# Half-steps, half weighings and division in token form in the first attention of a fused layer

**Profiler page.** The page is one execution under the profiler, slowest core; times in us unless marked ns, Lnnn a source line. Parts: engine busy times, 40 slices in busy tenths (PEclk is TensorE's granted clock), DMA queues, the critical chain, the costliest instruction groups (busy, mean ns, idle before and its releaser), DMA issues. The chain is left out here.

```text
span 303.0 us, 5018 instructions; the slowest of 8 cores (299.8 to 303.0 us)
## 1 busy us (share of the span) xinstructions
PE 284.2 (94%) x1849; PEld 209.5 (69%) x1849; DVE 186.6 (62%) x434; ACT 161.6 (53%) x383; POOL 127.9 (42%) x96
## 2 busy tenths in 40 slices
PE   8999898989998999999988998997999999999995
PEld 6645433333446787877876775696987997998884
DVE  3158966776486565433697137737789448657673
ACT  3554756766751432225676153354974686584830
POOL 4126639500036330000375538063479659857300
PEclk9999968999999999999989998799999999999999
DMA  7993230000000960000000009223000000000002
GB/s 190 243 261 98 74 138 3 1 1 3 1 0 9 291 223 2 0 0 2 0 1 2 2 8 333 77 77 133 2 0 2 0 3 3 0 0 2 0 3 69
DMA packets 5576, 17.11 MB, mean 56 GB/s; under 512 B 544, under 2 KB 2336, under 8 KB 5168
## 3 DMA queue, kind: packets, MB, share of 16 engines
q1 hardware_dynamic: 5120, 13.64, 15.8%
q0 software_dynamic: 432, 3.15, 3.0%
HBM read 16.23 MB, written 0.52 MB: 55 GB/s over the span
## 5 line engine op out<-in xcount | busy, mean ns | idle before, releaser
L1037 DVE TENSOR_REDUCE mtok<-ps 128x1 f32<-128x512 f32 x64 | 40.6, 684 | 11.9 <-PE ps L618 11.4
L423 ACT ACTIVATE p_t<-ps 128x1024 f32<-128x1024 f32 x32 | 32.1, 1023 | 16.8 <-PE ps L646 16.8
L618 PE MATMUL ps<-stack_k,stack_q 64*128 64x512 f32 x64 | 26.3, 479 | 3.9 <-DVE mtok L1037 3.5
L1564 ACT ACTIVATE p<-ps,fneg 128x129 f32<-128x129 f32 x64 | 22.7, 375 | 7.5 <-DVE fneg L2001 7.5
L1485 POOL TENSOR_TENSOR p<-p,frec 128x1032 f32<-128x1032 f32 x7 | 13.4, 1911 | 25.0 <-DVE frec L2009 25.0
L646 PE MATMUL ps<-stack_q,stack_k 64*128 64x512 f32 x64 | 20.8, 462 | 0.6 <-ACT stack_k L401 0.6
L618 PEld LDWEIGHTS ps<-stack_k,stack_q 64*128 64x128 f32 x64 | 10.8, 194 | 14.9 <-issue 12.2
L1474 POOL TENSOR_TENSOR w_lo<-raw_second,w_hi 128x1024 fp32r<-128x1024 f32 x6 | 14.4, 2406 | 12.2 <-ACT w_hi L1512 12.2
L1682 PE MATMUL ps<-xg_hi,w_hi 128*128 128x256 f32 (+1 forms) x64 | 18.3, 286 | 0.1
L1951 DVE SCALAR_TENSOR_TENSOR not_after<-ps,logits,mask_b 128x512 bf16<-128x512 f32 (+3 forms) x32 | 15.5, 541 | 4.7 <-PE ps L1659 4.7
L659 PE MATMUL ps<-p_t,va 128*32 128x512 f32 x128 | 18.0, 636 | 0.0
(11 more groups left out here) (321 smaller groups left out, 831.3 us busy)
## 6 DMA issues: line engine op xcount, KB each, us to landing
mlp_raw<-in_wm POOLq DMA_DIRECT2D x3, 1024.0 KB, 5.8
raw_first<-in_ws SPq DMA_DIRECT2D x6, 512.0 KB, 5.5
raw_second<-in_ws SPq DMA_DIRECT2D x6, 512.0 KB, 4.3
wall<-in_wc SPq DMA_DIRECT2D x1, 2312.0 KB, 15.8
wa<-in_wa SPq DMA_DIRECT2D x2, 512.0 KB, 7.3
wb_raw<-in_wb SPq DMA_DIRECT2D x1, 896.0 KB, 12.6
x<-in_x SPq DMA_DIRECT2D x1, 512.0 KB, 3.8
out<-x SPq DMA_DIRECT2D x4, 128.0 KB, 1.8
```

The costliest lines, as they stand in the source:

```text
L423: act.activation(p_t[:, step % 2, 2 * b:2 * b + 2, :], halves(bank(exp_banks(step, b), 2)), ACT.Exp, scale=0.25)\
L618: pe.matmul(bank(score_bank(u)), stack_q[rows, pair, c * P:(c + 1) * P], stack_k[rows, pair, :], start=True, stop=True).then_inc(s["s_ps"], 1)
L1037: dve.tensor_reduce(mtok[:, c, column:column + 1], bank(score_bank(u)), AX, ALU.max).then_inc(s["smax"], 1)
L1564: act.activation(p[:, u // 2, h, :], bank(2 * (u % 2) + a // 2)[:, (a % 2) * S1:(a % 2 + 1) * S1], ACT.Exp, bias=fneg[:, c:c + 1], accum_o ...
```

**Starting point.**

| What | Value |
|---|---|
| TensorE busy | 284.2 us, 94% of the span |
| VectorE busy | 186.6 us, 62% |
| ScalarE busy | 161.6 us, 53% |
| Granted TensorE clock, mean of the core | 0.972 |
| Maxima on VectorE (L1037) | 64 of 684 ns |
| Exponentials of the loop on ScalarE (L423) | 32 of 1023 ns, with 16.8 us idle before them |
| Combining even and odd heads, last pair (L1055) | 0.73 us at 91.02 us |
| Copy of the reciprocals, last pair (L1069) | 0.57 us at 91.95 us |
| Routing weights on TensorE (L706) | 0.97 us at 95.82 us |
| The last six weighings start at | 76.15, 79.02, 81.26, 83.58, 86.31 and 88.36 us |

**Computes.**

```python
# per core: x (512, 256), 16 heads of 16; the change acts on this first block
def _attention(x, Wq, Wk, Wv, Wo):
    attn = jnp.einsum('blhd,bmhd->bhlm', q, k) / scale
    p = jax.nn.softmax(attn, axis=-1)
    o = jnp.einsum('bhlm,bmhd->blhd', p, v).reshape(B, L, D)
    return o @ Wo.T
def _swiglu(x, gate_w, hid_w, out_w):
    return jax.nn.silu(x @ gate_w.T) * (x @ hid_w.T) @ out_w.T
x = x + _attention(_tc_rmsnorm(x, t, g1w, g1b, b1w, b1b), Wq, Wk, Wv, Wo)
x = x + _swiglu(_tc_rmsnorm(x, t, g2w, g2b, b2w, b2b), gate_w, hid_w, out_w)
# after it: a local and a linear attention (4 and 12 heads), a quaternion
# rotation of the features, and a routed attention whose routing weights are
# the rotation's table times w_qr and w_kvr
```

**Modification.** The loop is issued in 32 half-steps of one exponential each. The scores of half-step h+2 are issued ahead of the weighing of an earlier step, which is cut into halves of the query tokens. Each group's heads are transposed to token form, where numerator and denominator lie in the same row; VectorE divides there (`shares`), and the quotients are transposed back once for each pair of groups. The last group ends by halves of the tokens. `keep_warm` products are added ahead of the scores in the second half of the lead and ahead of the loop, and taken from the tail behind the loop, where only two stay. The first two gate and hidden blocks are computed together. The computation of the rotation tables and the routing constants on VectorE moves from the loop's end into the first blocks of the feed-forward, the routing weights into the linear attention's projections. Two of the four selection strips are made on VectorE.

```diff
-            rec_rows = hn_a[:, 0:2, :].rearrange("p t (k n) -> p (t k) n", n=P)
+            shares_tok = hn_a[:, :, :].rearrange("p (o t) (k n) -> p o (t k) n", o=2, n=P)
...
+        LEAD_FILL, FILL = 12, 6
...
+            def exps(h):
+                step, b = h // 2, h % 2
+                act.wait_ge(s["st_ps"], 2 * h + 2)
                 if step >= 2 and b == 0:
                     act.wait_ge(s["pv_done"], step - 1)
-                act.activation(p_t[:, step % 2, 2 * b:2 * b + 2, :], halves(bank(exp_banks(step, b), 2)), ACT.Exp, scale=0.25)\
+                act.activation(p_t[:, step % 2, 2 * b:2 * b + 2, :], halves(bank(exp_banks(h), 2)), ACT.Exp, scale=0.25)\
                     .then_inc(s["exp_done"], 1)
...
-            for strip in range(4):
+            for strip in (0, 2):
...
-            for step in range(STEPS):
-                g, kt = step // NT, step % NT
-                exps(step, 0)
-                if kt == 2 and g + 1 < NG - 1:
-                    maxima_row(g + 1)
-                exps(step, 1)
-                if kt == 0 and 0 < g < NG - 1:
-                    heads_out(g - 1)
-            heads_out(NG - 1)
+            for h in range(2 * STEPS):
+                exps(h)
+                if h in (3, 11):
+                    maxima_row(h // 8 + 1)
+                if h in (9, 17):
+                    heads_out(h // 8 - 1)
+            last_heads_out()
+            shares_back(0)
+            shares_back(1)
...
+                if filled:
+                    keep_warm(1, score_bank(u))
                 pe.matmul(bank(score_bank(u)), stack_q[rows, pair, c * P:(c + 1) * P], stack_k[rows, pair, :],
                           start=True, stop=True).then_inc(s["s_ps"], 1)
...
-            def scores_less_max(step, j):
-
+            def scores_less_max(h):
+
+                step, b = h // 2, h % 2
                 g, kt = step // NT, step % NT
-                if kt == 0 and j == 0:
+                if kt == 0 and b == 0:
                     pe.wait_ge(s["mrow_back"], 32 * (g + 1))
-                h, b = 4 * g + j, j // 2
-                if j % 2 == 0:
-                    need(pe, "exp_done", 2 * step + b - 1)
-                if step == 0 and j == 0:
-                    pe.wait_ge(s["stack_ready"], 2 * NPAIR)
-                    pe.wait_ge(s["va_ready"], 4)
-                if step == 0 and b:
+                need(pe, "exp_done", h - 1)
+                if h == 1:
                     pe.wait_ge(s["smax"], LEAD)
-                rows = slice(64 * (h % 2), 64 * (h % 2) + 64)
-                pe.matmul(bank(exp_banks(step, b) + j % 2), stack_k[rows, h // 2, kt * P:(kt + 1) * P],
-                          stack_q[rows, h // 2, :], start=True, stop=True).then_inc(s["st_ps"], 1)
-
-            def weigh(step):
+                pair = 2 * g + b
+                for e in range(2):
+                    rows = slice(64 * e, 64 * e + 64)
+                    pe.matmul(bank(exp_banks(h) + e), stack_k[rows, pair, kt * P:(kt + 1) * P],
+                              stack_q[rows, pair, :], start=True, stop=True).then_inc(s["st_ps"], 1)
+
+            def weigh(step, half):
 
                 g, kt = step // NT, step % NT
                 pe.wait_ge(s["exp_done"], 2 * step + 2)
-                if step == 0:
-                    pe.wait_ge(s["va_ready"], 4)
-                if kt == 0 and g:
-
+                if kt == 0 and g and half == 0:
                     pe.wait_ge(s["osb_ready"], g)
+                if step == STEPS - NT and half:
+                    pe.wait_ge(s["smax"], UNITS)
+                cols = half_cols(half)
                 for j in range(4):
-                    last = pe.matmul(bank(6)[STRIP * j:STRIP * (j + 1), :],
-                                     va[:, kt, 4 * g + j, :], p_t[:, step % 2, j, :],
-                                     start=(kt == 0), stop=(kt == NT - 1))
-                last.then_inc(s["pv_done"], 1)
-
-            def turned_heads(g):
-
-                pe.wait_ge(s["osb_ready"], g + 1)
-                if g == 0:
-                    pe.wait_ge(s["mrow_ready"], NG - 1)
-                if g == 2:
-                    pe.wait_ge(s["smax"], UNITS)
+                    last = pe.matmul(bank(weigh_bank(g, half))[STRIP * j:STRIP * (j + 1), cols],
+                                     va[:, kt, 4 * g + j, :], p_t[:, step % 2, j, cols],
+                                     start=(kt == 0 and (half == 0 or g == NG - 1)), stop=(kt == NT - 1),
+                                     skip_group_check=True)
+                if half or step == STEPS - 1:
+                    last.then_inc(s["pv_done"], 1)
+
+            def turned_heads(g, tiles=range(NT)):
+
+                half = tiles[0] // 2
+                if half:
+                    pe.wait_ge(s["last_osb"], 1)
                 else:
-                    need(pe, "den_read", g)
-                if g == 3:
-                    pe.wait_ge(s["oT_ready"], 1)
-                for k in range(NT):
-                    last = pe.transpose(bank(DEN_BANKS[g])[:, k * P:(k + 1) * P], osb[:, g % 2, k * P:(k + 1) * P], ident)
+                    pe.wait_ge(s["osb_ready"], g + 1)
+                    if g == 0:
+                        pe.wait_ge(s["mrow_ready"], NG - 1)
+                    need(pe, "shares_done", g)
+                for k in tiles:
+                    last = pe.transpose(bank(den_bank(g, half))[:, k * P:(k + 1) * P], osb[:, g % 2, k * P:(k + 1) * P], ident)
                 last.then_inc(s["den_ps"], 1)
 
-            def spread(pair):
-
-                pe.wait_ge(s["rspread_ready"], pair + 1)
-                for k in range(NT):
-                    last = pe.transpose(bank(7)[:, k * P:(k + 1) * P], rec_rows[:, k, :], ident)
-                last.then_inc(s["spread_ps"], 1)
+            def shares_back(pair, tiles=range(NT)):
+
+                half = tiles[0] // 2
+                if pair == 0:
+                    pe.wait_ge(s["mrow_ready"], NG)
+                pe.wait_ge(s["shares_done"], 2 + 2 * pair + half)
+                for k in tiles:
+                    last = pe.transpose(bank(BACK_BANKS[pair][half])[:, k * P:(k + 1) * P], shares_tok[:, pair, k, :], ident)
+                last.then_inc(s["turned_back"], 1)
...
+            def first_gate_hidden():
+
+                pe.wait_ge(s["mlp_lo"], 3)
+                for k in range(ND):
+                    pe.wait_ge(s["hTb_high"], k + 1)
+                    for m in range(2):
+                        for part in gate_parts(m):
+                            high_products(*part, k)
+                pe.wait_ge(s["hTb_low"], ND)
+                for m in range(2):
+                    gate, hidden = gate_parts(m)
                     low_products(*gate).then_inc(s["gate_ps"], 1)
                     low_products(*hidden).then_inc(s["hid_ps"], 1)
...
-                    scores(u)
+                    scores(u, LEAD_FILL <= u)
                 for stage, which in stages:
                     stage(which)
-            for step in range(STEPS):
-                g, kt = step // NT, step % NT
-                units = units_in(step)
-                for j in range(4):
-                    scores_less_max(step, j)
-                    if units:
-                        scores(units[j])
-                    if kt == 2 and j == 1 and g + 1 < NG:
-                        maxima(g + 1)
-                    if step in (11, 12) and j == 1:
-                        keep_warm(1, 1)
-                if step:
-                    weigh(step - 1)
-                if step in (9, 11, 13):
-                    turned_heads((step - 9) // 2)
-                if step == 12:
-                    spread(0)
-                if step >= 14:
-                    output_a(0, range(2 * step - 28, 2 * step - 26))
-            weigh(STEPS - 1)
+            pe.wait_ge(s["stack_ready"], 2 * NPAIR)
+            pe.wait_ge(s["va_ready"], 4)
+            keep_warm(FILL, 4)
+            for h in range(2):
+                scores_less_max(h)
+                scores(LEAD + 2 * h)
+                scores(LEAD + 2 * h + 1)
+            for h in range(2 * STEPS):
+                if h + 2 < 2 * STEPS:
+                    scores_less_max(h + 2)
+                for u in (LEAD + 2 * h + 4, LEAD + 2 * h + 5):
+                    if u < UNITS:
+                        scores(u)
+                if h in (2, 10, 18):
+                    maxima(h // 8 + 1)
+                if h % 2:
+                    weigh(h // 2, 0)
+                elif h:
+                    weigh(h // 2 - 1, 1)
+                if h in (19, 21, 26):
+                    turned_heads(h // 2 - 9 if h < 26 else 2)
+                if h == 23:
+                    shares_back(0)
+                if h in (28, 30):
+                    output_a(0, [h // 2 - 14])
+            weigh(STEPS - 1, 1)
+            output_a(0, [2])
+            turned_heads(NG - 1, range(0, 2))
+            output_a(0, [3])
```

(194 more changed lines are left out.)

14 lines of the change are left out of this document (4 added, 10 removed).

**After the run.** The edit cost 1.1% of the run time.

The changed kernel takes 308.45 us (median of 5 runs) against 305.48 us before: the ratio is 1.0114, 95% interval 1.0069 to 1.0158, so it is slower by 1.1%. The forecast was 299.4 us, between 295.0 and 303.5. The span of the profiled execution went from 303.0 to 306.7 us on the slowest core.

A forecast was written before the change was run, and what follows sets the result against it. No engine is full where the change acts: VectorE and TensorE wait for each other. Terms 2.4 + 0.5 + 1.1 + 2.8 + 0.5 - 1.2 = 6.1 us, all on the path, give 299.4 us, between 295.0 and 303.5.

The forecast's parts named there:

- the price of the fillers: Ahead of the first attention's loop: the six fillers there cost 0.3 us; no cost was given for those in the lead.
- hold up the clock at the loop's start: Stretch 36.50 to 48.10, granted clock 0.71: fillers in the lead should keep the clock up, 1.4 us back.
- The loop: First attention: half-steps cut ten steps with maxima from 3.39 to about 3.15 us, 2.4 us less; last six give 0.5 us.
- The tail: Last weighing to first gate product: token-form division and halves give 2.8 us, paired gate blocks and fewer fillers 0.5 us.
- The moved work: Routing weights (0.97 us) enter TensorE-bound work, rotations may hold the feed-forward's VectorE once: minus 1.2 us.
- The way to slower: Feed-forward: 17 fewer tail fillers halve the clock while half weighings eat the loop's gain; about 307 us; slower given 0.12.

**Why the prediction was wrong.**

**The main cause.** The twelve `keep_warm` products put ahead of scores in the lead, and the six ahead of the loop, lie on the path and make the stretch from the first scores to the loop's first product 23.7 us instead of 16.6 us. With all 18 taken out of the changed kernel that stretch is 16.6 us again and the time is 0.9950 of before instead of 1.0114, so they cost 1.0114 / 0.9950 = 1.65% or 5.0 us (0.9 to 2.4% by the ends of the two intervals; each ratio is to the kernel before on the same chip). That is less than the 7.1 us of the lead, as without them four of eight cores lose 1.6 us to the clock further on. Put alone into the kernel before, they give the same 23.7 us and spans of 306.9 to 310.5 us on the four cores that can be compared, where it had 299.8 to 303.0 us.

**The step that failed: the price of the fillers.** The prediction counted 0.3 us for the six fillers ahead of the loop and, without giving a reason, nothing for the twelve in the lead. Measured: 5.5 us for the twelve (the lead falls from 23.7 to 18.2 us without them) and 1.6 us for the six. A filler of 128 rows and a score of 64 rows start 0.43 us apart, whereas two scores or selections on different halves of the rows start together (with the fillers out, two scores lasted 0.39 us in all at 29.93 us). A pair of units then takes 2.17 us of TensorE, and VectorE, whose maxima take 0.69 us each, waits. With fillers of 64 rows and the same columns the twelve cost 0.8 us: TensorE had room in the lead, but only for products of that form.

**What they were to bring.** The prediction had them hold up the clock at the loop's start, for 1.4 us. In the traced execution of the changed kernel they did so on no core. On core 5 before, the granted clock fell to half (1.2 GHz) about 40.4 to 47.3 us, which is 3.9 us into the loop; after, about 48.4 to 55.2 us, 4.3 us into it. The drop moved with the loop and kept its length of 6.8 us (two of the eight cores before had one of 10.2 us, none after). By stretch, before and then after:

```profile
40.30:47.10 6.80, 6.75 (x29) 2.38 (x31) 3.72 (x7) 3.31 (x4) 2.18 (x3) 0.51 0.42 154
```

```profile
48.30:55.10 6.80, 6.76 (x35) 2.48 (x38) 3.19 (x6) 2.76 (x4) 6.65 (x3) 0.51 0.00 1
```

In the kernel before with the fillers, one of the four cores that can be compared had no such drop, and its loop took 50.2 us where its neighbour's took 52.5 us; so escaping it is worth 2.3 us, more than the 1.4 us counted. With the twelve fillers of the lead taken out of the changed kernel and the six ahead of the loop left in, both cores that can be compared had a drop of only 3.4 us and loops of 51.3 and 51.4 us: the six gave back 1.0 us of their 1.6 us.

So fillers do act on the clock, but not reliably. Of the 32 cores in the four executions behind the ratio, 12 have a mean clock of 0.989, and their spans are 303.9 to 304.8 us. Of more than 140 such cores of the kernel before, none had more than 0.983. Only one of the four executions has its trace, and none of the 12 cores is in it, so in which stretch they gained is not shown; all of them are still slower than the kernel before, whose cores span 299.6 to 303.8 us.

**The loop.** Forecast: steps with maxima down from 3.39 to 3.15 us, the last steps slightly shorter, 2.9 us in all. That is the second step that failed: measured, the loop is 52.3 us before and after. The undisturbed step came out at 3.17 us, as forecast. Three things took the gain. The start: the fourth step's exponentials begin 13.55 us into the loop instead of 12.40 us, because ScalarE waits for a buffer of exponentials that comes free only with the second half weighing; with whole weighings it is 12.4 us again, and then a step takes 3.59 us and the loop 53.6 us. The steps in which ScalarE also copies a group's heads take 3.6 us, so that seven steps after the start average 3.25 us against 3.45 us before: 1.4 us gained. And the end gave nothing: from the eleventh step's exponentials to the last weighing product it is 96.4 - 80.38 = 16.0 us, against 88.8 - 73.05 = 15.75 us before. Sum: 1.15 - 1.4 + 0.25 = 0. The prediction had given the buffer and the copy no price. The price of the buffer is shown by the run with whole weighings; that of the copy and of the end is read from the traces and was not tested alone.

**The tail.** The forecast of 3.3 us from division in token form, halves of the tokens and fewer fillers was nearly right: from the last weighing to the first gate product 10.1 us instead of 13.0 us, 2.9 us less. No run takes its parts alone. After, core 5:

```profile
96.87 0.42 DVE L1092 COPY osb<-ps 128x256 f32<-128x256 f32 x1 [4.48 <-PE ps L681]
...
97.93 0.29 DVE L1103 TENSOR_TENSOR hn_a<-ps,small 128x128 f32<-128x128 f32 x1
...
101.22 0.69 DVE L1288 TENSOR_TENSOR xm<-x,ps 128x512 f32<-128x512 f32 x1 [0.18 <-PE ps L717]
...
106.47 0.47 PE L738 MATMUL ps<-hTb_hi,gate_hi 128*128 128x512 f32 x1 [0.85 <-ACT hTb_hi L520]
```

Copy, division and product go by halves, and the second sum starts 4.8 us after the last weighing product (96.4), where before it was 7.3 us (96.11 - 88.8).

**The moved work.** Forecast: 1.2 us lost to the routing weights and rotations. Measured: the feed-forward took 34.3 us before and 34.2 us after, so the rotations fitted in there. The routing weights did not: the second attention, in which they now stand (eight products from 150.0 us on core 5), took 40.9 or 41.0 us on every core after. On core 5 before it took 40.7 us, but with the clock at half for 3.4 us of it, from 156 us; the three cores before that had no such drop took 40.1 us. At the same clock the cost is 0.8 us, so this term was too large by 0.4 us only; no run moves the routing weights alone.

**The sum.** Against the forecast, the slowest core misses 6.8 us on the price of the fillers, 1.4 us on the clock, 2.9 us on the loop and 0.4 us on the tail. That is 11.5 us. Its span missed by 9.8 us, a gain of 6.1 us forecast and a loss of 3.7 us measured: the stretches with the moved work took 1.1 us less than forecast, the part behind them was 1.1 us shorter than before, and the first scores started 0.5 us later.

**The way to slower.** It was named as a clock drop in the feed-forward after 17 fillers left the tail, while the half weighings eat the loop's gain, at about 307 us. The gain of the loop was indeed eaten, but in the changed kernel no core shows the drop; that 307 us lies near the measured time is chance. With the 18 added fillers taken out as well, four of eight cores do have it, at the first gate products (granted clock 0.72 in 98 to 104 us), and gate and hidden products take 30.7 us instead of 29.1 us there. With whole weighings besides, again none of eight has it, so what decides it stays open. The risk was real and cost 1.6 us in the better variant, but is not why this kernel is slower.

**What to carry to other kernels.**

A product that only keeps TensorE busy has the price of its place: ahead of products on 64 rows, one of 128 rows stopped the two halves from overlapping and cost 0.46 us, one of 64 rows less than 0.1 us. Before counting on fillers, look in the trace for whether the clock falls where they are and whether the engine behind them then waits. Compare stretches at the same granted clock: a drop that only one side had hid the 0.8 us of the moved routing weights here. Cutting work into halves pays only if the buffer ahead comes free no later: count who waits for the second half.

**What the runs showed of the hardware.**

- Products of different height, in turn, start 0.43 us apart (512 columns, full clock), those of one height 0.24 us (29.64 to 29.88 us with the 64-row filler). The Trainium skill, "TensorE: Matmul & The Clock Gate", section "The mechanism", says that products on different row groups run at the same time; the trace agrees, a score and a selection starting at 33.48 and 33.49 us. The same section of the Trainium skill says in its list of what overlaps that a weight load does so with a product only when their row groups differ, though its text also lets loads into a background weight buffer go ahead; here the gate products on all 128 rows start 0.23 us apart with a load of 0.19 us for each (before, 102.11 and 102.34 us), so for these the line of that list does not hold and the measurement decides. The loads that are not hidden in these traces are those at a change of height: between filler and score each load starts with its own product (both at 33.48 us), 0.24 us after the load before it, whereas from a 64-row filler to its score the load starts 0.23 us ahead of its product (29.65 and 29.88 us).
- The drop of the granted clock began 3.9 us after the loop's start on core 5 before and 4.3 us after it in the changed kernel (0.9 to 3.9 us and 3.3 to 4.3 us over the eight cores), though TensorE had been busy for 7.00 of the 7 us from 37 to 44 us in the second case. Which activity decides it stays open. That cores of one execution differ in it (one of four without it, four of eight with another) means that the time of the slowest core is that of the least lucky one.
